# Seven constants in the issue order of a decoder block on one core

### Which function is being tuned?

```python
xn1 = _ln(x, g1, be1)
sa = _mha(xn1, xn1, Wq_s, bq_s, Wk_s, bk_s, Wv_s, bv_s, causal=True)    # scores / DH ** -0.5
x = x + (sa @ W1 + b1)
xn2 = _ln(x, g2, be2)
ca = _mha(xn2, encoder_out, Wq_c, bq_c, Wk_c, bk_c, Wv_c, bv_c, causal=False)   # 64 context rows
x = x + (ca @ W2 + b2)
xn3 = _ln(x, g3, be3)
x = x + jax.nn.relu(xn3 @ Wf1 + bf1) @ Wf2 + bf2
...
text_proj = einsum('blh,oh->blo', x, Wt) + bt
vision_proj = einsum('bkh,oh->bko', mean(context), Wv) + bv             # one row for each sequence
agreement = sum(text_proj * vision_proj, axis=-1)
for _ in range(3):
    routing = softmax(coupling, axis=1)                                  # over the 1024 tokens
    gate = sigmoid(text_proj @ Wg_t.T + (routing * vision_proj) @ Wg_v.T + bg)
    fused = x + gate * routing * vision_proj
    coupling = coupling + agreement
out = layernorm(fused) * gamma + beta
```

### What does the change do?

No instruction is added, removed or altered; seven numbers on the scale of the issue order are.

- `ln_times`: the normalizing steps `nm` of the sequences behind the first (ScalarE) move from 0.68 to 0.74 of the stretch between load and transpose.
- `order2`, first chunk: the projection `2w1` moves from 15.9 to 15.92, and the steps of the layer norm with all that is placed relative to them from 16.22 to 16.25.
- `order2`, all tiles: the two transposes `2tu` of the probabilities move from 0.98 to 0.94 of a tile's length, while the copies `2te` behind them stay.
- `order3`: the four `ag` of chunks 0 to 6 move from 17.75, 18.05, 18.35 and 18.65 to 17.5, 17.6, 17.7 and 17.8. The next chunk's first `hs` has the position 17.7 (17 + 0.7), and of two steps with the same position the one listed first, here the `ag`, goes first.
- `order3`: `r1` to `r6` move ahead by 0.75, and the elementwise steps `e1` to `e8`, which are placed relative to them, by 0.05.

```diff
@@ def ln_times
-    out += [(ld + (0.68 + 0.08 * i) * d, ("nm", b, qt, i)) for i in range(2)]
+    out += [(ld + (0.74 + 0.08 * i) * d, ("nm", b, qt, i)) for i in range(2)]
@@ def order2
-            ld, sp, w1, step, ln = 15.78, 15.86, 15.9, 0.07, 16.22
+            ld, sp, w1, step, ln = 15.78, 15.86, 15.92, 0.07, 16.25
...
-            t += [(X + (0.98 + 0.05 * hf) * T, ("2tu", n, hf)), (X + (1.02 + 0.06 * hf) * T, ("2te", n, hf))]
+            t += [(X + (0.94 + 0.05 * hf) * T, ("2tu", n, hf)), (X + (1.02 + 0.06 * hf) * T, ("2te", n, hf))]
@@ def order3
-            t += [(B + 17.05 + 0.1 * i, ("xa", c, i)), (B + (17.75 + 0.3 * i if c < 7 else 17.5 + 0.1 * i), ("ag", c, i))]
+            t += [(B + 17.05 + 0.1 * i, ("xa", c, i)), (B + 17.5 + 0.1 * i, ("ag", c, i))]
...
-        at = 34 * b + 35.7
+        at = 34 * b + 34.95
         t += [(at + a, (s, b)) for a, s in ((0, "r1"), (0.1, "r2"), (1.3, "r3"), (1.5, "r4"), (1.8, "r5"), (3, "r6"), (0.2, "rl"))]
         for j in range(8):
-            n, s = 8 * b + j, at + 3.3 + 3.6 * j
+            n, s = 8 * b + j, at + 4 + 3.6 * j
```

### What did one profiled run look like?

One profiled execution on the slowest core, in us unless ns is written; L12 is line 12 of the kernel. 1 busy time (PEld: TensorE's weight loads), 2 busy tenths in 40 slices (PEclk: granted clock), 3 DMA queues, 4 the chain that ended last, 5 costly groups with the idle time before them and its releaser, 6 DMA issues.

```text
span 2374.7 us, 31670 instructions
## 1 busy us (share of the span) xinstructions
PE 2223.8 (94%) x11334; PEld 1606.6 (68%) x11334; DVE 1414.0 (60%) x3348; ACT 867.5 (37%) x1598; POOL 934.5 (39%) x943
## 2 busy tenths in 40 slices
PE   6999999999999999878999998999999999999996
PEld 4665565556555655436777776788887887788784
DVE  4377757775777566745666667553446545554636
ACT  3145645554556455443333434221112121121213
POOL 1057666666677667773433333110112202021212
PEclk9999999989999999799999999999999999999998
DMA  7265544544455346321121112321111111211011
GB/s 231 29 90 85 104 66 78 92 91 66 77 96 97 66 78 96 104 72 49 68 80 54 58 54 76 116 85 54 36 67 58 67 62 54 94 54 67 32 36 49
DMA packets 106321, 177.31 MB, mean 75 GB/s; under 512 B 18334, under 2 KB 23454, under 8 KB 106160
## 3 DMA queue, kind: packets, MB, share of 16 engines
q1 hardware_dynamic: 106164, 175.29, 31.0%
HBM read 83.67 MB, written 40.13 MB: 52 GB/s over the span
## 4 chain that ended last, share of the span: by engine, by line
PE 75%; DVE 9%; issue 6%; ACT 4%; POOL 3%; DMA 2%; SPq 0%; POOLq 0%; ACTq 0%; DVEq 0%
PE psum L55 18%; PE psum L56 17%; PE psum L57 17%; PE psum L793 5%; PE psum L743 5%; PE psum L781 4%; PE psum L701 1%; PE psum L802 1%; DVE psum L995 1%; POOL es L658 1%; PE psum L754 1%; ACT sx L1342 1%; DMA ks<-stage 1%; PE psum L1296 1%; PE psum L720 1%
## 5 line engine op out<-in xcount | busy, mean ns | idle before, releaser
L658 POOL TENSOR_TENSOR es<-es,er 128x512 f32<-128x512 f32 (+3 forms) x640 | 589.6, 958 | 346.4 <-PE psum L793 305.8
L891 ACT ACTIVATE er<-psum 128x512 f32<-128x512 f32 (+3 forms) x640 | 279.8, 470 | 327.7 <-DVE psum L1006 191.4
L995 DVE CUSTOM_DVE_ANT_0 psum<-psum,mask_ts 128x384 f32<-128x384 f32 (+3 forms) x512 | 248.7, 502 | 231.3 <-PE psum L743 230.1
L743 PE MATMUL psum<-ks,qs 96*128 96x512 f32 (+3 forms) x768 | 270.8, 378 | 22.4 <-DMA ks<-stage 11.0
L781 PE MATMUL psum<-qs,ks 100*128 100x512 f32 (+3 forms) x768 | 261.9, 375 | 18.3 <-DVE mx L999 9.9
L1846 ACT ACTIVATE fy<-psum,cols 128x512 f32<-128x512 f32 x128 | 88.2, 689 | 453.2 <-PE psum L57 452.6
L743 PEld LDWEIGHTS psum<-ks,qs 96*128 96x128 f32 x768 | 145.6, 197 | 123.4 <-issue 48.8
L999 DVE TENSOR_REDUCE mx<-psum 128x1 f32<-128x512 f32 x256 | 175.4, 685 | 68.2 <-PE psum L743 67.6
L781 PEld LDWEIGHTS psum<-qs,ks 100*128 100x128 f32 x768 | 145.7, 196 | 92.5 <-DVE mx L999 24.2
L55 PE MATMUL psum<-fh,hh 128*128 128x512 f32 x512 | 201.1, 393 | 7.1 <-DVE hl L1947 7.1
L55 PE MATMUL psum<-fah,fh 128*128 128x512 f32 x512 | 203.4, 397 | 0.0
(11 more groups left out here) (257 smaller groups left out, 4507.4 us busy)
## 6 DMA issues: line engine op xcount, KB each, us to landing
qs<-stage SPq DMA_DIRECT2D x96, 256.0 KB, 5.6
ks<-stage SPq DMA_DIRECT2D x96, 256.0 KB, 6.7
rs<-rs_d SPq DMA_DIRECT2D x32, 256.0 KB
sa_d<-rs SPq DMA_DIRECT2D x32, 256.0 KB, 2.1
sx<-sa_d SPq DMA_DIRECT2D x8, 1024.0 KB, 5.6
xt<-in_x SPq DMA_DIRECT2D x32, 256.0 KB, 5.9
x_d<-xt SPq DMA_DIRECT2D x32, 256.0 KB, 2.0
fw<-in_Wf SPq DMA_DIRECT2D x16, 512.0 KB, 5.3
```

Of the source, the lines that this page charges most:

```text
L658: e.tensor_tensor(es, es, er, ALU.add).then_inc(s_add.sem, 1)
L743: t = e.matmul(bank1(*s)[:, v * wd:v * wd + wd], Q.qs[par][0:96, i, 128 * ti:128 * ti + 128], Q.ks[par][0:96, i, c0:c0 + wd], start=True, ...
L891: e.activation(dst, bank1("sc", g, c2, j, i)[:, off:512], ACT.Exp, scale=SCALE).then_inc(s_freeS.sem, 1)
L995: t = e.tensor_tensor_reduce(out=ps, in0=ps, in1=mask_ts[:, 512 - wd:512], scale=1.0, scalar=-3e38, op0=ALU.add, op1=ALU.max, accum_out=mx ...
```

### How long did it take before?

| | before |
|---|---|
| median of 3 runs | 2376.25 us (2376.2 to 2376.49) |
| the profiled execution's own time | 2376.49 us |
| its span | 2374.7 us |
| mean granted TensorE clock | 0.971 |
| TensorE busy | 2223.8 us, 94% |
| VectorE busy | 1414.0 us, 60% |
| ScalarE busy | 867.5 us, 37% |
| GpSimd busy | 934.5 us, 39% |

### What happened to the run time?

Slower: a run takes 0.79% more time than it did.

The changed kernel took 2393.27 us (median of 6 runs, 2387.04 to 2397.59) against 2376.22 us for the kernel before (6 runs, 2363.9 to 2377.72) measured beside it. The ratio is 1.0079, 95% interval 1.0053 to 1.0103: slower by 0.8%, or by 12.6 to 24.5 us. Its profiled execution took 2390.8 us, with a span of 2389.0 us against 2374.7.

What follows compares the result with a forecast made beforehand. TensorE, fed almost without a gap in the feed-forward stage, was taken to add any operand delay to the time: 5.6 us there, cross-attention +1 and about -1, normalization cancelling, about +5.5 us in sum; 2381.5 us, range 2373 to 2388.

Steps and rivals of the forecast that it cites:

- The mechanism and the sum of the waits: Feed-forward chunk boundaries: sums delay the hidden split up to 2.5 us, about 1.1 given back at three; 5.6 us in all.
- the price of a wait: Feed-forward stage: TensorE is fed almost without a gap, so whatever delays an operand is added to the time; 5.6 us.
- The later normalization should cancel out: ScalarE's normalizing steps, moved later: expected to cancel out, with no time added to the sum.
- Cross-attention, forecast as +1 and -1 us: Earlier probability transposes wait for GpSimd's product, 1 us in all; first projections shifted behind attention may hide about 1 us.
- The other term: Shift of the first projections behind attention: may hide about 1 us of waits.
- The strongest way to a faster kernel: Feed-forward: earlier gating tail and shorter queue remove 1.81 and 0.91 us waits at three boundaries, 8 us, giving 2368; chance 0.17.

### Why was the prediction wrong?

The kernel became 0.8% slower, 17 us by the medians. The forecast was 5.5 us and a range that ended 5 us under the measured median.

**The main cause.** In the feed-forward stage three of four agreement sums were put on VectorE ahead of the split of the next chunk's first hidden tile, which TensorE is about to use. At three of the seven chunk boundaries TensorE already waited 0.9 us for that split, and the sums lengthened this to 3.2 us; behind most of these waits TensorE's clock fell to its lower level. With this part of the change alone the kernel took 2388.39 us against 2377.16, and with the changed kernel's sums put back behind the split it took 2378.66 us instead of 2393.27. Waits and clock make up this part of the loss in about equal shares: in the kernel with that part alone, 6.2 us of waits (8.1 more for the split, 1.9 less for the residual sum) and 5.8 us of matmuls at 0.43 us instead of 0.23.

**The mechanism and the sum of the waits: right, the sum with some luck.** The forecast counted 2.5 us of delay, less 1.1 us that the earlier gating steps give back: 1.4 us at each of the boundaries behind chunks 2, 4 and 6, 1.4 us at the first boundary and nothing behind the odd chunks, 5.6 us in all. In the changed kernel's trace the split's wait grew by 2.26 to 2.33 us at the three, and the wait for the residual sum in front of it shrank by 0.01, 0.94 and 0.96 us. So behind chunk 2, where the wait for the residual sum had been 1.0 us and not 1.8, nothing was given back and the boundary cost 2.3 us instead of 1.4. The first boundary got a wait of 0.95 us instead of 1.4, and one behind an odd chunk 0.23. The sum is 6.1 us; the misses at single boundaries about cancel. The delay was 2.3 and not 2.5 us because the step behind the last sum needn't wait for its accumulator to be read.

**The step that failed: the price of a wait.** The forecast priced a wait of TensorE at its own length and gave the clock no term, without a reason. Behind the waits of 3.19 and 3.21 us the changed kernel's matmuls started 0.43 us apart for 7 and 14 matmuls, which adds 21 x 0.2 = 4.2 us. With the waits this is 10.3 of the 11.3 us that stage three grew. The Trainium skill's page "TensorE: Matmul & The Clock Gate", section "Wait — 56ns, not 53.3ns?", gives a pitch of 426.7 ns for 512 columns at the lower level, and the trace agrees with its 0.43 us. For the upper level it gives 215.7 ns; these split matmuls run at 0.23 us there, and the measured number holds for this kernel.

**"The later normalization should cancel out": wrong.** Moving the normalizing steps of three sequences back in ScalarE's order brought six more waits of TensorE and 9.0 us more of waiting for the normalized rows. On its own it took 2379.72 us against 2377.16, ratio 1.0013 (0.9998 to 1.0027). Most of the 9 us doesn't reach the end, and where it is taken up isn't shown. The forecast gave no reason for the cancelling, and the trace before had too little slack for it: at the last of each sequence's four pairs of tiles the transposes already waited 1.7 us, and at the two middle pairs the rows were ready only 0.4 and 0.6 us before their use (in the first of the three sequences). In the changed kernel the wait at the last pair is 2.2 us, and those at the middle pairs, six in all, are new: 1.25 and 1.27 us.

**Cross-attention, forecast as +1 and -1 us: a small miss.** The first chunk's later projections and the earlier transposes alone took 2378.68 us against 2377.16, ratio 1.0015 (1.0001 to 1.003): 0.2 to 7 us. The added wait for GpSimd's product was 0.9 us against the 1 us forecast. The other term, 1 us of waits hidden behind attention, failed: the idle stretch of 3.3 us in front of the first projection became a wait of the same length for the exponentials.

**The strongest way to a faster kernel** was that the earlier gating steps and a shorter queue remove the waits of 1.81 and 0.91 us at three boundaries, 8 us. A quarter of it is real: with the gating steps 0.05 earlier and the sums left where they were, the wait for the residual sum fell from 1.8 to 0.9 us at two boundaries and the split's wait stayed at 0.9. From its first hidden tile on stage three took 808.0 us, 2.0 less than before, where three traces with the order of before lie within 0.1 us. No run has this part alone, so its worth as a time isn't measured.

The parts add up: 11.2 us for stage three's part, 2.6 for the normalization and 1.5 for cross-attention by the medians, or 10.9 + 3.1 + 3.6 = 17.6 us by the ratios, against 18.8 us for the whole by its ratio. Of the 11.5 us between the forecast of +5.5 and the measured +17, stage three's part holds 5.6 (11.2 against 5.6), the normalization 2.6 and cross-attention 1.5; the last two have intervals of several us, and 1.8 us are left over.

### What carries over to other kernels?

In an in-order queue the place of a cheap step is priced by what stands behind it: put work that nobody waits for behind the step that feeds the bottleneck engine, even when it is ready first. The Trainium skill's page "PSUM — Partial Sum Buffer", section "Engine vs sequencer instructions", states that the queues of ScalarE, VectorE and GpSimd are strict FIFO; this trace agrees, with 2.3 us of sums that went in front of a split whose input had long been there.

Before moving work ahead of a step, look whether its consumer already waits for it. If it does, the delay is added to that wait, less what the waits ahead of it give back. And price a longer wait on TensorE with the clock as well: here a wait of 3.2 us mostly brought 1.4 to 2.8 us more behind it. Read the traces before for waits that the lower clock already follows; in this kernel one of 1.4 us was enough at another place, so none of the lengths seen here is a safe limit.

### What did the runs show of the hardware?

- Single short waits can bring TensorE's lower clock in a stage that otherwise keeps it full. At the boundaries behind chunks 2, 4 and 6, and in one trace each, it never followed three waits of 1.5 us and followed one of three waits of 2.35 us; in two traces it followed five of six waits of 3.2 us.
- The length of the wait doesn't decide alone. At the end of cross-attention a wait of 1.4 us was followed by the lower clock in six of eight traces; there TensorE had idled 0.74 us three times in the 21 us before. At one and the same place it follows in one execution and not in another, so one trace without a fall proves nothing.
- After a fall behind a long wait 7 to 14 matmuls of 512 columns ran at 1.2 GHz, 0.43 us apart, before the upper level came back: 1.4 to 2.8 us for one wait.
- A sum with an accumulator takes 0.84 us on VectorE when the next sum, as here, waits for a semaphore that it sets, and 0.6 us when another step follows.
